# One stage of a six-stage decoder kernel: V products in four runs, logarithms of norms by 128-row products

## The chip, the cores and the metric

One core of one Trainium2 chip runs the whole program. The metric is the device time of one execution in microseconds (us). TensorE is called PE below, VectorE DVE, ScalarE ACT, GpSimd POOL, and SyncE, which issues the DMAs, SP.

## What is computed

The reference is a decoder with two layers over x of shape 8 x 512 x 256 in float32. Each of its six parts is followed by a layer norm of x plus the part's output. The change lies in the fourth (stage 3, counted from 0), a causal attention over a window of 128 keys with 16 heads of 16 numbers:

```
g    = x Wg^T + bg, v = x Wv^T + bv              # split into 16 heads
corr = (g_i . g_j) / (|g_i| |g_j| + 1e-8)
corr = (corr * mask + 1) / 2                     # mask: j <= i and j >= i - 128
fitness = 1 / (denom * sum(1 / denom)), denom = mean_j(corr) + 0.5
out  = softmax_j(corr * fitness, masked) v, then Wo and bo
x    = layernorm(x + out)
```

## The kernel before

**Stages.** Six stages run one after another, each over the eight rows of the batch. A row has four tiles (QT = 4) of 128 tokens. Stage 3 is `windowed_attention`. Its five engines each run their own instruction stream, in order, and meet at semaphores.

**Steps.** A row has 32 steps. Step s works on a pair of heads p = s // 4 and on query tile qt = s % 4, against the key tile before and its own: 256 keys, and 128 for qt = 0. The streams of the rows overlap: `iteration(b)` runs 32 steps, and what is late in row b - 1 is done in the first steps of row b. Rows 1 to 6 are a loop on each engine.

**What a step does.** `dots` (L2172) multiplies 16 rows of `eT`, the unit vectors of a head, for two heads. The row groups of the 128 partitions hold four heads, 32 partitions each: 16 numbers, and in the 17th a quarter of the logarithm of the norm, which takes the part of the 1e-8 through a tanh. `log_norms` (L2164), once in four steps, spreads that logarithm: for each of two heads it multiplies a 17-row slice of the matrix `l1a_pick` (ones in partitions 16, 48, 80, 112, zeros elsewhere) with the same 17 partitions of `eT`, 512 columns wide, so that all 128 output partitions get the logarithm of each key's norm, in the banks `LB[0]` and `LB[1]`. ACT's `tanh` (L2342) reads it, POOL masks (L2565, L2569), DVE's `corrs` (L2449) multiplies with the dots and sums, POOL masks again. Ten steps later ACT takes the exponential (L2355), eleven steps later PE transposes it (L2187), and twelve steps later ACT or DVE copies the transposed tile into `probsT` (L2300, L2302).

**V products.** `values` (L2200) multiplies, for a group of four heads (gr), `probsT` with V. It runs over four key tiles k, in 16 matmuls, which are 32 instructions, one 32-column block of the array for each head, all into bank `Z`. It starts at step 20, 28, 4 and 12 (`VALUE_STEP` 20, then each eight steps), when the copies of the eight steps of the group are there. One step later ACT copies `Z` to `z_raw` (`copy_z`, L2365). V of the next row comes through `v_next` and is moved to `L.v` by POOL (`move_values`, L2586) in step 14, four tiles one after another. V has a 17th column of ones, so that `Z` also holds the sums of the probabilities.

**The end of a row.** For each half of the heads SP writes the sums to DRAM and loads them spread over 128 partitions (`write_sums`, L2093, L2095), DVE inverts them (`invert`, L2473, steps 1 and 17), SP writes and loads them again in eight DMAs (`write_inverse`, L2100, L2107), POOL multiplies (`normalise`, L2593, steps 8 and 21), PE multiplies with Wo (`output_item`, L2243, items o0 and o1 in steps 23 and 25), DVE adds the residual (L2479, steps 24 and 26) and takes moments (step 27), POOL the inverse deviation (L227, step 28), DVE the result (L215, step 30).

**Order.** Which item PE runs at which step is written by hand in the table `AT`. The items are t (transposes of tokens, L2208), g and v (projections, L2219), E (transposes of unit vectors, L2228), s (sums for the fitness, L2235) and o. They share the banks 6 and 7 in turn. Within a step PE does the log norms, the dots of the step before, the V products, the items and the transposes. No planner is at work; each wait is on a count that the code computes.

Of the kernel before, what the change touches and what calls it, by code (L numbers as in the profile page):

```python
# [23 lines left out]
ALU = mybir.AluOpType  # L24
# [3 lines left out]
P = 128  # L28
T = 512
# [18 lines left out]
def wait_positive(eng, s, value):  # L48
    if not isinstance(value, int) or value > 0:
        eng.wait_ge(s, value)  # L50
# [428 lines left out]
def build(nc, a, out, layers=(0, 1, 2, 3, 4, 5)):  # L479
    NB = a["x"].shape[0]  # L480
    ET = mybir.EngineType
    with ExitStack() as root:
# [80 lines left out]
        bring(3, "l1a_wo", t, 4, D)  # L563
        bring(3, "l1a_pick", t, P)
        bring(3, "l1a_bg", t, D)
# [1388 lines left out]
        def windowed_attention(l):  # L1954
# [7 lines left out]
            CORRS, TANHS, PROBS = 32, 8, 8  # L1962
            EXP_LAG, TURN_LAG, COPY_LAG, VALUE_STEP, Z_STEP = 10, 11, 12, 20, 21
            with nc.cleanup_on_exit():
# [37 lines left out]
                def head_rows(p, j):  # L2002

                    return 32 * (2 * (p % 2) + j)
# [9 lines left out]
                def wait_copies(eng, b, s):  # L2014

                    for e in range(2):
# [5 lines left out]
                AT = {0: ["t0"], 1: ["t1"], 2: ["s7"], 3: ["g0"], 4: ["E3"], 5: ["g1"], 6: ["s0"], 10: ["s1"], 14: ["s2"], 15: ["E0"], 16: ["v0"],  # L2022
                      18: ["s3"], 19: ["v1"], 21: ["E1"], 22: ["s4"], 23: ["o0"], 25: ["o1"], 26: ["s5"], 28: ["E2"], 30: ["s6"]}
                NEXT = ("t0", "t1", "g0", "g1", "v0", "v1", "E0", "E1", "E2")
# [60 lines left out]
                with nc.Block() as block:  # L2085
# [64 lines left out]
                    def _(pe):  # L2150
# [5 lines left out]
                        def log_norms(b, p):  # L2156

                            if p % 2 == 0:
                                e, n = (0, p // 4 + 1) if p // 2 % 2 == 0 else (1, p // 4 + 1)
                                pe.wait_ge(eT_copied[e], b * 2 + n)  # L2160
                            wait_positive(pe, tanh_done, b * STEPS + QT * p)
                            for j in range(2):
                                r = head_rows(p, j)
                                nc.tensor.matmul(LB[j], w["l1a_pick"][r:r + d + 1, :], eT[r:r + d + 1, p // 2, :], start=True, stop=True).then_inc(lb_ready, 1)  # L2164

# [23 lines left out]

                        def values(b, gr):  # L2190

                            wait_copies(pe, b, 8 * gr + 7)
                            wait_positive(pe, z_copied, b * G + gr)
                            if gr == 0:
                                pe.wait_ge(v_moved, b * QT + QT)
                            for k in range(QT):
                                n = min(2 * P, T - k * P)
                                for i in range(4):
                                    h = 4 * gr + i
                                    last = nc.tensor.matmul(Z[32 * i:32 * i + 32, k * P:k * P + n], L.v[:, k, 32 * h:32 * h + 32], probsT[:, gr % 2, i, 2 * P * k:2 * P * k + n],  # L2200
                                                            start=(k == 0), stop=(k == QT - 1), skip_group_check=True)
                            last.then_inc(values_done, 1)
# [57 lines left out]
                        def iteration(b):  # L2260
                            for s in range(STEPS):
                                if s % QT == 0 and present(b, s):
                                    log_norms(b, s // QT)
                                if present(b, s - 1):
                                    dots(b, s - 1)
                                if s % 8 == VALUE_STEP % 8 and present(b, s - VALUE_STEP):
                                    if s >= VALUE_STEP:
                                        values(b, (s - VALUE_STEP) // 8)
                                    else:
                                        values(b - 1, (s + STEPS - VALUE_STEP) // 8)  # L2270
                                for name in AT.get(s, []):
                                    if exists(b, name):
                                        item(b, name)
                                if present(b, s - TURN_LAG):
                                    transposes(b, s - TURN_LAG)
# [14 lines left out]
                    def copy_probsT(eng, e, b, s):  # L2290
                        p, qt = place(s % STEPS)
                        c0 = first_col(s)
                        x0, gr, i = 2 * P * qt - P + c0, p // 2, 2 * (p % 2)
                        eng.wait_ge(probsT_ready, b * STEPS + s + 1)
                        if p % 2 == 0 and qt < 3:
                            wait_positive(eng, values_done, b * G + (gr if s >= 0 else gr - G) - 1)
                        out = probsT[:, gr % 2, i:i + 2, x0:x0 + 2 * P - c0]
                        in_ = TB.rearrange("p (j c) -> p j c", j=2)[:, :, c0:2 * P]
                        if e == 0:
                            nc.scalar.activation(out, in_, ACT.Copy).then_inc(probsT_copied[0], 1)  # L2300
                        else:
                            nc.vector.tensor_copy(out, in_).then_inc(probsT_copied[1], 1)  # L2302
# [12 lines left out]
                    def _(act):  # L2315
# [6 lines left out]
                        def value(b, c):  # L2322
                            wait_ready(act, b, f"v{c}")
                            wait_positive(act, v_moved, b * QT + QT)
                            nc.scalar.activation(v_next[:, 2 * c:2 * c + 2, :], bank_of(b, f"v{c}").rearrange("p (t d) -> p t d", t=2), ACT.Copy).then_inc(v_copied, 1)
# [33 lines left out]
                        def copy_z(b, gr):  # L2359

                            act.wait_ge(values_done, b * G + gr + 1)
                            wait_positive(act, sums_written[gr // 2], b * 16)
                            if gr < 2:
                                wait_positive(act, z_normed, b * G - G + gr + 1)
                            nc.scalar.activation(z_raw[:, gr, :], Z, ACT.Copy).then_inc(z_copied, 1)  # L2365
# [37 lines left out]
                    def _(dve):  # L2403
# [89 lines left out]
                        def iteration(b):  # L2493
                            for s in range(STEPS):
# [25 lines left out]
                                if present(b, -1):  # L2520
                                    if s == 1:
                                        invert(b - 1, 0)
                                    if s == 17:
                                        invert(b - 1, 1)
                                    if s in (24, 26):
                                        add(b, (s - 24) // 2)
                                    if s == 27:
                                        moments(b - 1)
                                    if s == 30:
                                        dve_result(nc, dve, L, b - 1)  # L2530
# [17 lines left out]
                    def _(pool):  # L2548
# [31 lines left out]

                        def move_values(b):
                            pool.wait_ge(v_copied, b * 2 + 2)
                            wait_positive(pool, values_done, b * G)
                            for k in range(QT):
                                apart(pool, L.passed["pool"])
                                nc.gpsimd.tensor_scalar(L.v[:, k, :].rearrange("p (h c) -> p h c", c=32)[:, :, 0:d],  # L2586
                                                        v_next[:, k, :].rearrange("p (h c) -> p h c", c=d), 1.0, 1.0, ALU.mult, ALU.mult).then_inc(v_moved, 1)

# [8 lines left out]
                        def iteration(b):  # L2597
                            for s in range(STEPS):
# [13 lines left out]
                                if present(b, 0) and s == 4:  # L2612
                                    half_logs(b, 3)
                                if present(b, 0) and s == 14:
                                    move_values(b)
                                if present(b, -1):
                                    if s == 8:
                                        normalise(b - 1, 0)
                                    if s == 21:
                                        normalise(b - 1, 1)  # L2620
                                    if s == 28:
                                        pool_rstd(nc, pool, L, b - 1)
                                if present(b, 0) and s == 29:
                                    if isinstance(b, int) and b == 0:
                                        pool.wait_ge(bias_made, 1)
                                    pool_bias(nc, pool, L, b)
# [45 lines left out]
def lay_out(inputs):  # L2672
# [50 lines left out]
    a["l1a_bo"] = rows(i["L1_attn_bo"])  # L2723
    pick = np.zeros((128, 128), np.float32)
    pick[16::32] = 1
    a["l1a_pick"] = pick
    W1, Ws1 = i["L1_ffn_W1"], i["L1_ffn_Ws1"]
# [45 lines left out]
```

## Time and profile before

| what | value |
|---|---|
| median of 3 runs | 4765.73 us (4765.1 to 4799.81) |
| the profiled execution | 4772.24 us |
| its span, first to last instruction | 4770.4 us |
| TensorE clock granted, mean | 0.906 |
| PE busy | 4157.3 us, 87% |
| DVE busy | 2374.9 us, 50% |
| ACT busy | 1769.2 us, 37% |
| POOL busy | 1205.8 us, 25% |

The profile divides the span in 40 slices of 119.3 us. Busy time is the time in which an engine executes; matmuls overlap one another, and their ends are modelled. The granted clock is the share of TensorE's full 2.4 GHz that the chip allows, either all of it or one half; a value between is a mean over time. The profile names instructions by line of the kernel and by the arrays they write and read. Here `arena` stands for most of the working memory of the stage (`eT`, `probsT`, `z_raw`, `inverse`), `weights_odd` for the buffer that holds `l1a_pick`, the weights, `corr` and `v_next`, and `bank` for all PSUM banks.

### The profile page before, as it was taken

Reading aid. Unit: us, or ns where it says so; the run is one execution under the profiler, and the core shown is the slowest. Engines: PE = TensorE matmul, PEld = TensorE weight load, DVE = VectorE, ACT = ScalarE, POOL = GpSimd, SP = SyncE. Lnnn points to the kernel's source line nnn. Section 1 sums busy time; section 2 is a strip of 40 time slices with the busy share of each in tenths; the row PEclk is TensorE's granted clock in tenths of the full one; section 3 lists DMA queues with packets and bytes.
Section 4 is the critical chain, followed back from the end, with each engine's and each line's share of the span. In section 5 each row is a group of like instructions: output and inputs, shape, how many; then the busy total and the mean of one; then the engine's idle time right before and its main releaser. Section 6 shows DMA issues by size and latency. Waiting matters only on the chain. (4 is left out here: it accounts for less than half of the span.)

```text
span 4770.4 us, 71932 instructions
## 1 busy us (share of the span) xinstructions
PE 4157.3 (87%) x20364; PEld 2512.6 (53%) x20364; DVE 2374.9 (50%) x6374; ACT 1769.2 (37%) x4341; POOL 1205.8 (25%) x2195
## 2 busy tenths in 40 slices
PE   7888888888889887878877989888699999699998
PEld 4555555454444445656664555554333333487877
DVE  4444444553554556556444555554366665334343
ACT  4333333443443431110114666655165555211111
POOL 2222222332332323323224555554100000000000
PEclk9999999999999998889886777776699999899999
DMA  1000000001100100000001100000544442000000
GB/s 61 14 14 13 14 5 9 13 10 60 33 16 16 33 9 30 13 26 13 26 9 39 33 23 28 23 27 25 151 114 112 104 99 72 30 18 22 14 26 14
DMA packets 132762, 168.46 MB, mean 35 GB/s; under 512 B 20852, under 2 KB 95476, under 8 KB 131700
## 3 DMA queue, kind: packets, MB, share of 16 engines
q1 hardware_dynamic: 132600, 166.73, 12.1%
q8 instruction: 50, 0.82, 0.1%
q14 instruction: 112, 0.92, 0.1%
HBM read 114.71 MB, written 51.38 MB: 35 GB/s over the span
## 5 line engine op out<-in xcount | busy, mean ns | idle before, releaser
L344 POOL TENSOR_SCALAR arena<-arena 128x512 f32<-128x512 f32 (+3 forms) x800 | 465.8, 585 | 1318.3 <-DVE arena L456 1254.8
L435 ACT ACTIVATE arena<-bank,arena 128x512 f32<-128x512 f32 (+3 forms) x768 | 440.2, 579 | 285.1 <-DVE arena L452 281.7
L452 DVE TENSOR_REDUCE arena<-bank 128x1 f32<-128x512 f32 (+3 forms) x768 | 415.7, 547 | 227.5 <-PE bank L379 138.3
L388 PE MATMUL bank<-consts,arena 128*128 128x128 f32 x2304 | 388.7, 287 | 135.7 <-DVE arena L425 101.0
L1309 DVE TENSOR_REDUCE arena<-bank 128x1 f32<-128x512 f32 x512 | 339.6, 688 | 212.7 <-PE bank L1082 207.1
L227 POOL TENSOR_TENSOR small<-small,consts 128x4 f32<-128x4 f32 x48 | 48.8, 1017 | 1453.3 <-DVE small L207 1440.9
L388 PEld LDWEIGHTS bank<-consts,arena 128*128 128x128 f32 x2304 | 247.5, 141 | 305.9 <-POOL arena L344 166.0
L1236 ACT ACTIVATE arena<-bank 128x512 f32<-128x512 f32 x512 | 295.8, 597 | 291.9 <-PE bank L1093 277.8
L375 PE MATMUL bank<-arena 64*128 64x512 f32 (+3 forms) x1536 | 360.4, 536 | 9.5 <-ACT arena L435 7.6
L1498 PE MATMUL bank<-experts_parts 128*128 128x512 f32 x1440 | 352.2, 395 | 14.9 <-DVE experts_parts L1620 14.3
L156 ACT ACTIVATE arena<-bank 128x512 f32<-128x512 f32 (+1 forms) x152 | 90.8, 597 | 723.8 <-PE bank L126 318.4
L423 ACT ACTIVATE arena<-bank 128x512 f32<-128x512 f32 (+3 forms) x384 | 187.8, 489 | 340.6 <-PE bank L388 340.2
L1498 PEld LDWEIGHTS bank<-experts_parts 128*128 128x128 f32 x1440 | 272.1, 190 | 76.7 <-issue 14.5
L398 PE MATMUL bank<-arena 128*64 128x512 f32 (+3 forms) x1536 | 273.3, 498 | 15.3 <-DVE arena L425 13.5
L1732 PE MATMUL bank<-arena_parts 128*128 128x512 f32 x1152 | 279.5, 405 | 6.9 <-DVE weights_even L1884 6.9
L157 DVE TENSOR_SCALAR arena<-bank 128x512 f32<-128x512 f32 (+1 forms) x152 | 104.9, 690 | 353.6 <-PE bank L126 328.8
L2172 PE MATMUL bank<-arena 16*128 16x256 f32 (+1 forms) x1024 | 219.5, 514 | 57.4 <-DVE weights_odd L2449 56.5
L194 DVE TENSOR_TENSOR hbuf<-bank,residual 128x256 f32<-128x256 f32 x128 | 54.4, 425 | 423.7 <-PE bank L176 423.7
L1093 PE MATMUL bank<-arena_parts 50*128 50x512 f32 x512 | 241.2, 499 | 22.4 <-ACT arena L1236 17.5
L1082 PE MATMUL bank<-arena_parts 48*128 48x512 f32 x512 | 246.0, 518 | 15.9 <-DMA arena_parts<-l1x_k_rows 12.8
L1732 PEld LDWEIGHTS bank<-arena_parts 128*128 128x128 f32 x1152 | 225.7, 197 | 57.8 <-DVE weights_even L1884 9.9
L2449 DVE SCALAR_TENSOR_TENSOR weights_odd<-arena,bank 128x256 f32<-128x256 f32 (+1 forms) x512 | 177.3, 383 | 149.9 <-PE bank L2172 108.4
(259 smaller groups left out, 7417.7 us busy)
## 6 DMA issues: line engine op xcount, KB each, us to landing
tokens_after<-result SPq DMA_DIRECT2D x40, 512.0 KB, 3.2
tokens<-tokens_after SPq DMA_DIRECT2D x40, 512.0 KB, 4.1
residual<-tokens_after SPq DMA_DIRECT2D x40, 512.0 KB, 3.9
l1x_q_rows<-arena_parts SPq DMA_DIRECT2D x24, 512.0 KB, 3.8
l1x_k_rows<-arena_parts SPq DMA_DIRECT2D x24, 512.0 KB, 3.8
arena_parts<-l1x_q_rows SPq DMA_DIRECT2D x64, 192.0 KB, 4.6
arena_parts<-l1x_k_rows SPq DMA_DIRECT2D x64, 192.0 KB, 5.0
arena<-l1a_inverse_rows SPq DMA_DIRECT2D x128, 64.0 KB, 2.0
```

The source lines that it names most:

```text
L344: nc.gpsimd.tensor_scalar(pr, pr, A.rinv[:, u:u + 1], 1.0, ALU.mult, ALU.mult).then_inc(A.probs_ready, 1)
L375: last = nc.tensor.matmul(S[:, 0:nk], A.query(pair, j, qt), A.keys(pair, j)[:, 0:nk], start=True, stop=not A.causal)
L388: last = nc.tensor.transpose(A.TB[u % 2][:, k * P:(k + 1) * P], A.probs[:, u % P_SLOTS, k * P:(k + 1) * P], A.ident)
L398: last = nc.tensor.matmul(A.Z[pair % 2][64 * j:64 * j + 64, c0:T], A.value(pair, j, k), A.probsT[:, pair % 2, j, k, c0:T], start=(k == 0), ...
L435: nc.scalar.activation(A.probs[:, u % P_SLOTS, 0:nk], A.S[u % PAIR_BANKS][:, 0:nk], ACT.Exp, bias=A.negmax[:, u:u + 1], accum_out=A.sums[: ...
L452: nc.vector.tensor_reduce(A.negmax[:, u:u + 1], A.S[u % PAIR_BANKS][:, 0:nk], AX, ALU.max, negate=True).then_inc(A.negmax_ready, 1)
L1082: nc.tensor.matmul(S[turn_of(UNITS * g + i)], q_stack[rows, tile, qt * P:(qt + 1) * P], k_stack[rows, tile, :], start=True, stop=True).the ...
L1093: nc.tensor.matmul(ST[n % 2], k_stack[rows, tile, k * P:(k + 1) * P], q_stack[rows, tile, :], start=True, stop=True).then_inc(stT_ready, 1)
L1236: nc.scalar.activation(probsT[:, turn_of(n // G), i % G, :], ST[n % 2], ACT.Exp, scale=d ** -0.5).then_inc(exp_done, 1)
L1309: nc.vector.tensor_reduce(negmax[g % 2][:, qt, column:column + 1], S[turn_of(n)], AX, ALU.max, negate=True).then_inc(max_done, 1)
L1498: last = nc.tensor.matmul(bank, wa, xa, start=(n == 0), stop=(n == len(parts) - 1))
L1732: last = nc.tensor.matmul(banks[m % RING][:], xa, wa, start=(n == 0), stop=(n == len(parts) - 1))
```

## The change

`l1a_pick` grows from 128 x 128 to 128 x 4 x 128: selector j has ones in partition 32 j + 16 alone. `log_norms` multiplies all 128 partitions of the selector with all 128 of `eT`, so that the zeros take the other heads out. `values` gets a key tile k and does its 4 matmuls alone; the four key tiles of a group run in steps 18, 20, 22 and 24 (and each eight later), each waiting only for the copies that it reads, the first also for the copy of `Z` of the group before. `values_done` counts key tiles, so its waiters multiply by four. `copy_z` comes in step 25. POOL moves V one tile at a time, in steps 11, 13, 15 and 17. Items o0 and o1 go to steps 25 and 27, `invert` to 4 and 20, `normalise` of the second half to 23, the adds to 26 and 28, moments to 28, the inverse deviation to 29, the result to 31, the residual's bias to 30.

```diff
-        bring(3, "l1a_pick", t, P)
+        bring(3, "l1a_pick", t, 4, P)
...
-            EXP_LAG, TURN_LAG, COPY_LAG, VALUE_STEP, Z_STEP = 10, 11, 12, 20, 21
+            EXP_LAG, TURN_LAG, COPY_LAG, VALUE_STEPS, Z_STEP = 10, 11, 12, (18, 20, 22, 24), 25
...
-                      18: ["s3"], 19: ["v1"], 21: ["E1"], 22: ["s4"], 23: ["o0"], 25: ["o1"], 26: ["s5"], 28: ["E2"], 30: ["s6"]}
+                      18: ["s3"], 19: ["v1"], 21: ["E1"], 22: ["s4"], 25: ["o0"], 26: ["s5"], 27: ["o1"], 28: ["E2"], 30: ["s6"]}
...
-                                r = head_rows(p, j)
-                                nc.tensor.matmul(LB[j], w["l1a_pick"][r:r + d + 1, :], eT[r:r + d + 1, p // 2, :], start=True, stop=True).then_inc(lb_ready, 1)
+                                nc.tensor.matmul(LB[j], w["l1a_pick"][:, 2 * (p % 2) + j, :], eT[:, p // 2, :], start=True, stop=True).then_inc(lb_ready, 1)
...
-                        def values(b, gr):
-
-                            wait_copies(pe, b, 8 * gr + 7)
-                            wait_positive(pe, z_copied, b * G + gr)
+                        def values(b, gr, k):
+
+                            wait_copies(pe, b, 8 * gr + 4 + min(k + 1, QT - 1))
+                            if k == 0:
+                                wait_positive(pe, z_copied, b * G + gr)
                             if gr == 0:
-                                pe.wait_ge(v_moved, b * QT + QT)
-                            for k in range(QT):
-                                n = min(2 * P, T - k * P)
-                                for i in range(4):
-                                    h = 4 * gr + i
...
+                                pe.wait_ge(v_moved, b * QT + k + 1)
+                            n = min(2 * P, T - k * P)
+                            for i in range(4):
+                                h = 4 * gr + i
...
-                            wait_positive(act, v_moved, b * QT + QT)
+                            wait_positive(act, v_moved, b * QT + 2 * c + 2)
...
-                            if gr < 2:
-                                wait_positive(act, z_normed, b * G - G + gr + 1)
+                            if gr == 0:
+                                wait_positive(act, z_normed, b * G - G + 2)
...
-                        def move_values(b):
-                            pool.wait_ge(v_copied, b * 2 + 2)
-                            wait_positive(pool, values_done, b * G)
-                            for k in range(QT):
...
+                        def move_values(b, k):
+
+                            pool.wait_ge(v_copied, b * 2 + k // 2 + 1)
+                            wait_positive(pool, values_done, (b * G - 1) * QT + k + 1)
...
-    pick = np.zeros((128, 128), np.float32)
-    pick[16::32] = 1
-    a["l1a_pick"] = pick
+    pick = np.zeros((128, 4, 128), np.float32)
+    for j in range(4):
+        pick[32 * j + 16, j] = 1
+    a["l1a_pick"] = pick.reshape(128, 512)
```

## Rows read from the trace of the kernel before

**Rows 1.** The page: span; clock and DMA in 40 slices; one DMA issue, median landing.

```profile
span 4770.4 us, 71932 instructions
...
PEclk9999999999999998889886777776699999899999
DMA  1000000001100100000001100000544442000000
...
arena<-l1a_inverse_rows SPq DMA_DIRECT2D x128, 64.0 KB, 2.0
```

**Rows 2.** Stretches of time: length, busy by engine, granted clock, DMA share, GB/s.

```profile
2545.00:3345.00 800.00, 703.57 (x3948) 423.59 (x3944) 419.64 (x1726) 473.33 (x1207) 426.17 (x1009) 0.72 0.08 25
2971.09:2980.52 9.43, 8.78 (x56) 5.79 (x59) 5.36 (x26) 7.25 (x20) 5.58 (x16) 1.00 0.17 55
3166.76:3183.08 16.32, 16.26 (x56) 10.18 (x59) 5.31 (x26) 7.45 (x19) 5.21 (x14) 0.50 0.11 33
2848.65:2859.93 11.28, 9.62 (x42) 5.33 (x44) 8.55 (x30) 9.71 (x22) 9.24 (x17) 0.50 0.00 0
2848.50:2878.00 29.50, 27.70 (x124) 15.98 (x124) 15.54 (x60) 20.27 (x50) 18.93 (x43) 0.50 0.01 1
2878.60:2892.30 13.70, 11.86 (x98) 7.41 (x98) 9.08 (x39) 10.65 (x28) 7.54 (x17) 1.00 0.13 40
2892.30:2895.70 3.40, 3.00 (x7) 2.47 (x8) 1.13 (x5) 0.33 (x1) 2.86 (x8) 0.50 0.00 0
3309.00:3345.00 36.00, 17.17 (x110) 9.79 (x108) 6.69 (x18) 9.32 (x22) 3.90 (x6) 0.55 0.12 32
```

The engines stand in the order PE, PEld (weight loads), DVE, ACT, POOL.

**Rows 3.** Timeline of PE in stage 3: start, length (us), engine, line, operation.

```profile
2837.30 0.86 PE L2164 MATMUL bank<-arena,weights_odd 17*128 17x512 f32 x2
2837.31 0.85 PE L2172 MATMUL bank<-arena 16*128 16x256 f32 x4
...
2838.51 1.72 PE L2200 MATMUL bank<-arena 128*32 128x256 f32 x32
...
2841.61 1.99 PE L2219 MATMUL bank<-weights_odd,xT 128*128 128x256 f32 x8
2843.44 0.60 PE L2187 MATMUL bank<-consts,arena 128*128 128x128 f32 x4
2843.97 0.70 PE L2172 MATMUL bank<-arena 16*128 16x256 f32 x4
2844.60 0.39 PE L2235 MATMUL bank<-arena 128*128 128x8 f32 x2
...
2857.71 1.22 PE L2164 MATMUL bank<-arena,weights_odd 17*128 17x512 f32 x2
2857.99 1.22 PE L2172 MATMUL bank<-arena 16*128 16x256 f32 x4
...
2859.71 3.21 PE L2200 MATMUL bank<-arena 128*32 128x256 f32 x32
...
2873.15 3.78 PE L2219 MATMUL bank<-weights_odd,xT 128*128 128x256 f32 x8
```

**Rows 4.** Waits in stage 3, PE's and ACT's: total us, times, longest.

```profile
PE bank L2172 <- DVE weights_odd L2449: 56.5, 82, 3.0
PE bank L2243 <- POOL arena L2593: 9.6, 7, 1.7
...
ACT arena L2342 <- PE bank L2164: 113.0, 64, 6.9
ACT arena L2365 <- PE bank L2200: 35.7, 19, 5.3
```

**Rows 5.** Timelines of DVE, SP's queue and POOL: the end of one row's second half.

```profile
2974.19 0.30 DVE L2473 RECIPROCAL arena<-arena 128x32 f32<-128x32 f32 x1
...
2976.07 3.58 SPq L2107 DMA_DIRECT2D arena<-l1a_inverse_rows  x8
...
2985.59 2.49 POOL L2593 TENSOR_TENSOR arena<-arena 128x512 f32<-128x512 f32 x2
```

More of the change, by code:

```diff
@@ L2188, in transposes @@
                             last.then_inc(probsT_ready, 1)
-                        def values(b, gr):
-                            wait_copies(pe, b, 8 * gr + 7)
-                            wait_positive(pe, z_copied, b * G + gr)
+                        def values(b, gr, k):
+                            wait_copies(pe, b, 8 * gr + 4 + min(k + 1, QT - 1))
+                            if k == 0:
+                                wait_positive(pe, z_copied, b * G + gr)
                             if gr == 0:
-                                pe.wait_ge(v_moved, b * QT + QT)
-                            for k in range(QT):
-                                n = min(2 * P, T - k * P)
-                                for i in range(4):
-                                    h = 4 * gr + i
-                                    last = nc.tensor.matmul(Z[32 * i:32 * i + 32, k * P:k * P + n], L.v[:, k, 32 * h:32 * h + 32], probsT[:, gr % 2, i, 2 * P * k:2 * P * k + n],
-                                                            start=(k == 0), stop=(k == QT - 1), skip_group_check=True)
+                                pe.wait_ge(v_moved, b * QT + k + 1)
+                            n = min(2 * P, T - k * P)
+                            for i in range(4):
+                                h = 4 * gr + i
+                                last = nc.tensor.matmul(Z[32 * i:32 * i + 32, k * P:k * P + n], L.v[:, k, 32 * h:32 * h + 32], probsT[:, gr % 2, i, 2 * P * k:2 * P * k + n],
+                                                        start=(k == 0), stop=(k == QT - 1), skip_group_check=True)
                             last.then_inc(values_done, 1)
@@ L2265, in iteration @@
                                     dots(b, s - 1)
[L2266 to L2270, printed above, removed]
+                                for k, first in enumerate(VALUE_STEPS):
+                                    if s % 8 == first % 8 and present(b, s - first):
+                                        if s >= first:
+                                            values(b, (s - first) // 8, k)
+                                        else:
+                                            values(b - 1, (s + STEPS - first) // 8, k)
                                 for name in AT.get(s, []):
@@ L2295, in copy_probsT @@
                         if p % 2 == 0 and qt < 3:
-                            wait_positive(eng, values_done, b * G + (gr if s >= 0 else gr - G) - 1)
+                            wait_positive(eng, values_done, (b * G + (gr if s >= 0 else gr - G) - 1) * QT)
                         out = probsT[:, gr % 2, i:i + 2, x0:x0 + 2 * P - c0]
@@ L2359, in copy_z @@
                         def copy_z(b, gr):
-                            act.wait_ge(values_done, b * G + gr + 1)
+                            act.wait_ge(values_done, (b * G + gr + 1) * QT)
                             wait_positive(act, sums_written[gr // 2], b * 16)
-                            if gr < 2:
-                                wait_positive(act, z_normed, b * G - G + gr + 1)
+                            if gr == 0:
+                                wait_positive(act, z_normed, b * G - G + 2)
                             nc.scalar.activation(z_raw[:, gr, :], Z, ACT.Copy).then_inc(z_copied, 1)
@@ L2520, in iteration @@
                                 if present(b, -1):
-                                    if s == 1:
+                                    if s == 4:
                                         invert(b - 1, 0)
-                                    if s == 17:
+                                    if s == 20:
                                         invert(b - 1, 1)
-                                    if s in (24, 26):
-                                        add(b, (s - 24) // 2)
-                                    if s == 27:
+                                    if s in (26, 28):
+                                        add(b, (s - 26) // 2)
+                                    if s == 28:
                                         moments(b - 1)
-                                    if s == 30:
+                                    if s == 31:
                                         dve_result(nc, dve, L, b - 1)
@@ L2579, in half_logs @@
                                                     1.0, 1.0, ALU.mult, ALU.mult).then_inc(half_copied, 1)
-                        def move_values(b):
-                            pool.wait_ge(v_copied, b * 2 + 2)
-                            wait_positive(pool, values_done, b * G)
-                            for k in range(QT):
-                                apart(pool, L.passed["pool"])
-                                nc.gpsimd.tensor_scalar(L.v[:, k, :].rearrange("p (h c) -> p h c", c=32)[:, :, 0:d],
-                                                        v_next[:, k, :].rearrange("p (h c) -> p h c", c=d), 1.0, 1.0, ALU.mult, ALU.mult).then_inc(v_moved, 1)
+                        def move_values(b, k):
+                            pool.wait_ge(v_copied, b * 2 + k // 2 + 1)
+                            wait_positive(pool, values_done, (b * G - 1) * QT + k + 1)
+                            apart(pool, L.passed["pool"])
+                            nc.gpsimd.tensor_scalar(L.v[:, k, :].rearrange("p (h c) -> p h c", c=32)[:, :, 0:d],
+                                                    v_next[:, k, :].rearrange("p (h c) -> p h c", c=d), 1.0, 1.0, ALU.mult, ALU.mult).then_inc(v_moved, 1)
                         def normalise(b, c):
@@ L2613, in iteration @@
                                     half_logs(b, 3)
-                                if present(b, 0) and s == 14:
-                                    move_values(b)
+                                if present(b, 0) and s in (11, 13, 15, 17):
+                                    move_values(b, (s - 11) // 2)
                                 if present(b, -1):
@@ L2618, in iteration @@
                                         normalise(b - 1, 0)
-                                    if s == 21:
+                                    if s == 23:
                                         normalise(b - 1, 1)
-                                    if s == 28:
+                                    if s == 29:
                                         pool_rstd(nc, pool, L, b - 1)
-                                if present(b, 0) and s == 29:
+                                if present(b, 0) and s == 30:
                                     if isinstance(b, int) and b == 0:
```

## The prediction

> **What bounds the kernel now.** The page comes first: 4770.4 us of span, and a TensorE clock that is near full in most slices and 0.6 or 0.7 in slices 22 to 28 [rows 1]. Stage 3 is 800 us of them. The stretches of time come next (groups of steps are cut where ScalarE starts their first tanh): TensorE (PE) is busy 703.57 of these 800 us, ScalarE 473, VectorE 420, GpSimd 426, at a granted clock of 0.72 [rows 2]. As the clock has two levels, 1.2 and 2.4 GHz, 0.72 means (1 - 0.72) x 2 x 800 = 448 us at the lower. The stage is bound by TensorE with a half clock for more than half of the time.
>
> What half the clock costs: the same four steps (s = 16 to 19, two V projections among them) took 9.43 us at full clock in one row of the batch and 16.32 us at half in another [rows 2], so 6.9 / 16.3 = 0.42 of the time at half clock is lost. In a light group (s = 8 to 11, no projection) at half clock, 11.28 us, ScalarE was busy 9.71: there at most 1.57 us or 0.14 is lost. I take 0.35, nearer to the upper end, because PE is busy 0.94 over a whole half-clock stretch of 29.5 us [rows 2].
>
> What the engine did before the clock moved: in those 29.5 us it ran 16-row and 17-row products, transposes and one run of 32 V products of 32 columns each; none raised the clock. Eight 128x128 products of 256 columns at 2873.15 came next [rows 3], and from 2878.6 the clock was full [rows 2]. This is what the first part of the change bears on.
>
> **Part 1, logarithms by 128 rows.** There are 64 such calls (8 rows x 8), each two matmuls, four instructions of 512 columns. Before, both matmuls use different row groups and run beside each other, and beside the dots: from the first log instruction to the next work, dots included, 1.21 us at full clock (2837.30 to 2838.51) and 2.00 at half (2857.71 to 2859.71) [rows 3]. After, they fill all rows and must follow one another. The nearest row with as many columns (4 x 512 = 8 x 256) over 128 rows is a projection item: 1.99 us at full clock, 3.78 at half. The next work starts 1.83 us after the first (2841.61 to 2843.44), so 0.16 of it overlaps; at half I take off 0.2, which leaves 3.58 [rows 3]. Behind them the dots take 0.63 (2843.97 to the next at 2844.60) and, a run being 1.22 instead of 0.70, some 1.13. So 2.46 against 1.21 is 1.25 us more at full clock, and 4.71 against 2.00 is 2.7 more at half. If all ran at full clock it would be 64 x 1.25 = +80 us; each one at half costs 1.45 more. If logs fall evenly on the L us that stay at half clock, that is 64 x 1.45 x L/800 = 0.116 L.
>
> Some of it fills idle time. PE itself waited 56.5 us for VectorE before dots [rows 4], and one step in four has a log ahead of them: -14 us (between 0 and -56). ScalarE already waits 113.0 us for the logs [rows 4]; that wait grows by about 0.7 us each, and ScalarE's busy 473 of 800 us absorbs it while PE is the bound. The selector matrix grows from 64 to 256 KB; it is loaded in the stage before, where the DMA digits are 0 or 1 [rows 1]: nothing.
>
> **Part 2, V products in four runs.** The same 32 instructions; per group three more starts, 8 rows x 4 groups x 3 = 96. A start costs nothing if the next kind of work runs into its tail; at most the tail that a run shows, 1.99 - 1.83 = 0.16 to 0.2 us, doubled where neighbours cannot overlap. I take 0.15: +14 us (0 to +40). In exchange ScalarE's in-order copy of Z, which sat 35.7 us waiting for the end of a run [rows 4], waits for eight instructions instead of 32, and the 1.7 to 3.2 us in which no dots are issued [rows 3] are cut up: -5 us, no more, since it is another engine's idle time. The Trainium skill, TensorEngine Tiling (Array Packing), section Key Properties, says that changing the tiling mode drains the engine; if every start cost a whole 0.3 us by it, the part would be +29. No row isolates a drain: dots after transposes follow without visible idle time.
>
> The four GpSimd moves of V become single ones at s = 11, 13, 15, 17. They are the same instructions, each behind a wait for one V run that PE has issued a step earlier; GpSimd is busy 426 of 800, so nothing. First V run two steps earlier needs only the copies of s = 5 (done at step 17), the same one-step distance as now. The new wait of the first run on the Z copy one step before: ScalarE runs ahead of PE, nothing, and up to 0.6 us x 32 = 19 if it does not.
>
> **Part 3, the tail of a row moves.** The Z copy comes four steps later, the reciprocal of the sums three, the normalisation two, output items two. Today in one row: reciprocal 2974.19, eight loads issued until 2979.65, each landing 2.0 us later, normalisation 2985.59 [rows 1, 5]. From reciprocal to the last landing are 7.5 us; four steps now, three then, which are some 7.3 us at full clock. From Z copy to reciprocal it is three steps as well, for two small DMAs of about 2 us each by the same landing. Both are just enough. PE's wait for the normalisation was 9.6 us in 7 cases [rows 4]; it may double: within +10, I put 0. The queue of SP holds these DMAs in the old order; the sums of half 0, which stood behind the store, now follow it. Adds and moments share step 28: 0.7 us in a burst on VectorE, whose slack covers it. If that cover is gone, 8 x 0.7 = 6 us.
>
> **Part 4, the clock.** It gives back 0.35 x (448 - L). How large is L after? Every four steps now hold one run of 128-row products as long as that projection item. Groups with projections or outputs should stay at full clock. In the five lighter groups of a row I allow one half-clock stretch of the shortest kind seen, 3.4 us [rows 2]: 5 x 8 x 3.4 = 136, and the draining end (0.55 over 36 us, 32 us at half) stays: L = 168, say 170. Bounds: 0 and 448.
>
> **Sum.** +80 - 14 + 14 - 5 = +75; clock -157 + 0.35 L; logs at half +0.116 L; together -82 + 0.47 L. At L = 170: -2 us. The profiled execution took 4772.24 us and would take 4770; the median of the three runs is 4765.7, 6.5 lower, which gives **4763 us**. The change pays about what it earns; it breaks even at L = 176. About 1% (48 us) is what a measurement of this kernel can tell from no change: L under 73 is faster than that, L over 279 slower.
>
> **Rivals.**
> - The clock stays full nearly throughout, L = 40: -82 + 19 = -63, 4703 us. For it: the full stretch of 13.7 us had PE busy only 0.87 of it [rows 2], and the long runs at 1.99 us recur every 10 us. Against: between two log runs there are some 7.5 us of just such work as ran at half for 29.5 us. Chance 0.30.
> - The clock rises behind each log run and falls before the next, because at full clock a run takes 1.83 us instead of 3.58 and is followed by the same light work. In the light groups half the time stays low, L = 330: +73, 4839 us, slower. Its place is s = 6 to 15 and 20 to 24, its price 0.47 us for each us at half clock, and it decides from L = 279. For it: a 3.4 us stretch at half with PE busy 3.00 [rows 2]. Chance 0.18.
> - The 128 rows do nothing to the clock: L = 448, +128, 4894 us. Against it stands that PE was busy 16.26 of 16.32 us at half clock [rows 2], so being busy did not raise it, and that full-array products did. The Trainium skill, TensorE: Matmul & The Clock Gate, section What's actually happening, ties the clock to how busy the engine has recently been and its advice is to avoid idle gaps; by that rule wider products in an engine already busy change nothing. The rows quoted disagree with it, so it keeps a chance of 0.10.
> - The forecast, L between 73 and 279: 0.42.
>
> **Numbers.** Faster 0.30, within 1% 0.42, slower 0.28. Cases of both signs hold most, so the forecast's own range is 4718 to 4813. The range of 8 in 10 runs from 4685 (L = 0) to 4840 (L = 330); the third rival and the worst of the unknown costs (+40 for the runs' starts, +19 for the Z copy) on top of a low clock are left out.
>
> **What the profile after would show.** Granted clock of the stage 0.88 or more for the forecast, 0.97 for the first rival, under 0.8 for the second, 0.72 for the third. The log group with 128 rows: four instructions in about 1.9 us at full clock, none beside the dots. V runs of eight in about 0.5 us. ScalarE's wait for the logs near 160 us, for V products near 10. Every group that shows its clock full and still takes over 12 us without output items would tell that another engine has become the bound. Wrong would be the forecast above all if the log products overlap after all, or if the waits for dots grow beyond 60 us.

## The result

The changed kernel took 4728.16 us (median of 10 runs, 4709.43 to 4740.02), the kernel before 4771.63 (10 runs, 4756.89 to 4799.86). The ratio on record is 0.9888, with a 95% interval of 0.9865 to 0.9911: faster by 1.1%. It is not the quotient of the two medians, which is 0.9909 and lies inside that interval. The profiled execution took 4734.59 us against 4772.24.

In the table and below, "stage" is the stretch from ScalarE's first tanh to its last in stage 3. Its time at half clock is worked out as 2 x (1 - granted clock) x length, the clock being one or one half. The clock is printed to 0.01, so each such time is good to about 8 us. This is the row for the kernel before (stretches of time: length, then busy time of PE, weight loads, DVE, ACT, POOL, then granted clock, DMA share, GB/s):

```profile
2545.80:3307.30 761.50, 684.70 (x3832) 413.06 (x3832) 411.30 (x1700) 462.44 (x1182) 420.72 (x999) 0.72 0.08 24
```

The same for the kernel after, and under it steps 8 to 11 and 12 to 15 of one row of the batch:

```profile
2550.05:3267.10 717.05, 659.92 (x3824) 373.28 (x3822) 422.00 (x1695) 457.19 (x1181) 418.21 (x999) 0.90 0.09 26
2931.09:2944.50 13.41, 10.53 (x54) 5.16 (x54) 9.52 (x31) 10.21 (x24) 9.22 (x18) 0.75 0.00 0
...
2944.50:2953.76 9.26, 8.41 (x58) 4.38 (x58) 5.49 (x24) 6.37 (x17) 6.12 (x17) 1.00 0.00 1
```

The stage lost 44.5 us, the whole execution 37.6; the stage also began 4.3 us later, and its start lies anywhere from 2545.5 to 2565.2 us in the runs below, though in the other stages only the load of the larger selector matrix changed. Half-clock time fell from 0.56 x 761.5 = 426 us to 143 (added up over the 64 groups of four steps it is 420 and 150). Of what is left, 67 us sit in steps 8 to 11, the same light group that ran at half clock before [rows 2]; steps 0 to 3, 12 to 15 and 28 to 31 have 22 to 24 each, steps 16 to 23 none.

TensorE's timeline after (start, length, line), to be read against [rows 3]:

```profile
2874.32 1.88 PE L2163 MATMUL bank<-arena,weights_odd 128*128 128x512 f32 x4
2876.13 0.70 PE L2171 MATMUL bank<-arena 16*128 16x256 f32 x4
2876.76 0.64 PE L2199 MATMUL bank<-arena 128*32 128x256 f32 x8
...
2936.43 0.83 PE L2171 MATMUL bank<-arena 16*128 16x256 f32 x4 [2.52 <-DVE weights_odd L2449]
...
2941.31 3.07 PE L2163 MATMUL bank<-arena,weights_odd 128*128 128x512 f32 x4
```

A log run takes 1.81 us at full clock from its start to the dots (2874.32 to 2876.13), and nothing runs beside it any more. From its start to the work behind the dots are 2.44 us, against 1.21 before [rows 3]. A V run of eight is busy 0.64 us, against 1.72 / 4 = 0.43 for a quarter of the old run. At 2936.43 TensorE has waited 2.52 us for VectorE; the clock falls there, at 2936.9, and is full again from 2943.7, while the next log run is under way. A wait of 2.5 us stands there in each of rows 1 to 6.

Its waits in the stage (total us, times, longest), and in a fence of its own one of ScalarE's, against [rows 4]:

```profile
PE bank L2171 <- DVE weights_odd L2449: 38.2, 44, 2.5
...
PE bank L2242 <- POOL arena L2593: 0.2, 1, 0.2
```

```profile
ACT arena L2342 <- PE bank L2163: 162.8, 64, 6.2
```

### The profile page after: what moved, and what is told of

It reads as the page before. It is cut to its first block and busy times, and to the rows that moved or that the text cites. A ratio compares the mean times of both kernels' runs of the same rounds, so it can differ in the third digit from the quotient of the medians.

```text
span 4732.8 us, 72083 instructions
## 1 busy us (share of the span) xinstructions
PE 4142.7 (88%) x20364; PEld 2477.9 (52%) x20364; DVE 2388.6 (50%) x6374; ACT 1764.6 (37%) x4341; POOL 1207.4 (26%) x2195
## 5 line engine op out<-in xcount | busy, mean ns | idle before, releaser
L2342 ACT ACTIVATE arena<-bank,arena 128x256 f32<-128x256 f32 (+1 forms) x512 | 201.2, 453 | 162.8 <-PE bank L2163 162.8
```

## The experiments

All ratios are to the kernel before. e1 to e4 were measured together, then e5 to e7, then e8 to e10 (e9 is the kernel after once more), then e11 and e12, these two on another chip than e1 to e10. Stage, clock and half-clock time come from one profiled execution each; the two of the kernel after differ by 2 and 15 us. Where an expectation names a clock of 0.86 for the kernel after or 0.81 for e6, it is that of the fixed stretch from 2545 to 3345 us, which reads lower than the stage alone.

| kernel | ratio (95%) | stage us | clock | at half, us |
|---|---|---|---|---|
| before | 1 | 761.5 | 0.72 | 426 |
| after | 0.9888 (0.9865 to 0.9911) | 717.1 | 0.90 | 143 |
| e1 logs only | 1.0074 (1.0052 to 1.0096) | 791.1 | 0.82 | 285 |
| e2 V and tail only | 1.0011 (0.9979 to 1.0044) | 761.7 | 0.71 | 442 |
| e3 64 rows | 1.0171 (1.0120 to 1.0222) | 836.7 | 0.74 | 435 |
| e4 17 rows twice | 1.0114 (1.0061 to 1.0167) | 808.9 | 0.72 | 453 |
| e5 log of step 8 twice | 0.9957 (0.9931 to 0.9982) | 750.8 | 0.87 | 195 |
| e6 one V run | 1.0023 (1.0000 to 1.0045) | 777.1 | 0.82 | 280 |
| e10 two V runs | 0.9971 (0.9941 to 1.0002) | 734.6 | 0.87 | 191 |
| e7 projection g1 later | 1.0009 (0.9984 to 1.0034) | 777.6 | 0.83 | 264 |
| e8 normalisation later | 0.9886 (0.9856 to 0.9916) | 723.9 | 0.89 | 159 |
| e9 after again | 0.9889 (0.9835 to 0.9943) | 719.3 | 0.89 | 158 |
| e11 filler in step 10 | 0.9880 (0.9849 to 0.9911) | 713.1 | 0.93 | 100 |
| e12 filler and e8 | 0.9907 (0.9877 to 0.9937) | 722.9 | 0.90 | 145 |

**e1, the log products alone.** The kernel before, with the selector matrix and this:

```diff
-  nc.tensor.matmul(LB[j], w["l1a_pick"][r:r + d + 1, :], eT[r:r + d + 1, p // 2, :], ...)
+  nc.tensor.matmul(LB[j], w["l1a_pick"][:, 2 * (p % 2) + j, :], eT[:, p // 2, :], ...)
```

> The kernel before with only the selectors and the 128-row log products; V products in one run at step 20, nothing else moved. Theory A (the 128-row products raise the clock and that pays for them, the V part is nearly neutral): granted clock of the stage 0.84 to 0.88, total 25 to 45 us under the kernel before. Rival B (the V part and the moved tail bring the gain by shorter waits, the log products only cost): 40 us or more above the kernel before. Rival C (they need each other, the V run as one block leaves a gap in which the clock falls): clock near 0.80, within 15 us of the kernel before.

None of the three sizes came true in full. The clock rose to 0.82 (C had said 0.80), but the kernel became slower by 0.74%, 29.6 us in the stage. TensorE's timeline around a fall, steps 12 to 15 of one row, and under it the clock there:

```profile
3092.72 3.22 PE L2199 MATMUL bank<-arena 128*32 128x256 f32 x32
...
3097.51 0.66 PE L2186 MATMUL bank<-consts,arena 128*128 128x128 f32 x4 [0.45 <-DVE arena L2301]
3098.39 0.70 PE L2171 MATMUL bank<-arena 16*128 16x256 f32 x4 [0.22 <-DVE weights_odd L2448]
...
3102.51 3.62 PE L2163 MATMUL bank<-arena,weights_odd 128*128 128x512 f32 x4
```

```profile
3096.20:3099.60 3.40, 2.73 (x21) 1.80 (x20) 2.56 (x11) 2.50 (x7) 1.53 (x5) 1.00 0.03 7
3099.60:3106.40 6.80, 6.80 (x19) 3.29 (x19) 1.90 (x10) 2.20 (x6) 2.77 (x8) 0.50 0.01 3
```

The V run is over at 3095.9, and from 3096.2 the clock is full. What follows until the fall is dots, transposes and a small product, with short waits. The clock is full again from 3106.4, when the next log run has ended. In the kernel after, a part of the V products stands between these steps, and the same group kept the full clock (2944.50 to 2953.76 above), in six of the eight rows for all of it or all but 0.3 us.

**e2, V in four runs and the later tail, logs over 17 rows.**

```diff
-  nc.tensor.matmul(LB[j], w["l1a_pick"][:, 2 * (p % 2) + j, :], eT[:, p // 2, :], ...)
+  nc.tensor.matmul(LB[j], w["l1a_pick"][r:r + d + 1, 2 * (p % 2) + j, :], eT[r:r + d + 1, p // 2, :], ...)
```

> The kernel after with the log products over 17 rows again; V in four runs and the later tail of a row stay. Theory A: clock of the stage stays 0.70 to 0.74, total within 15 us of the kernel before, on the slow side if 96 more starts cost 0.16 us each. Rival B: most of the gain stays, 30 us or more under the kernel before. Rival C: clock near 0.76, 10 to 20 us under.

1.0011 and a clock of 0.71, as A said. So each part alone brings nothing or costs, and both together bring 1.1%. That is the mechanism of e1's theory C, that they need each other; neither run had the time that its own C gave.

**e3, log products over 64 rows.**

```diff
+  r = 64 * (p % 2)
+  nc.tensor.matmul(LB[j], w["l1a_pick"][r:r + 64, 2 * (p % 2) + j, :], eT[r:r + 64, p // 2, :], ...)
```

> The kernel after with log products over the 64 rows that hold both heads of the pair; the dots issued behind them lie in the other 64 rows and can run beside them. If the clock follows how much of the array the products fill (A), it lies between: 0.76 to 0.82, and the total 0 to 25 us above the kernel after. If it follows only how long TensorE is busy (D), the clock is that of the kernel after, 0.86, and the total falls by up to 64 x 0.6 = 38 us through the overlap.

```profile
2553.00:3389.70 836.70, 790.33 (x3825) 435.43 (x3824) 425.71 (x1696) 459.25 (x1181) 418.93 (x999) 0.74 0.08 22
```

```profile
3001.81 3.78 PE L2164 MATMUL bank<-arena,weights_odd 64*128 64x512 f32 x4
3005.52 1.22 PE L2172 MATMUL bank<-arena 16*128 16x256 f32 x4
```

The first row is the stage, the other two are TensorE's timeline at half clock: the run takes 3.71 us to the dots and nothing overlaps it. It streams the same columns in about the same time as over 128 rows, TensorE is busy more (790 of 837 us, 94%, against 92% in the kernel after), and the clock stays at 0.74 against 0.90. D falls. A missed both its clock (0.76 to 0.82) and its time: 1.7% slower than before, not 0 to 25 us above the kernel after. Half the rows did not bring half of the effect, but nearly none of it. This pair gives the price of half clock: 836.7 - 717.1 = 119.6 us, less 64 x 0.1 for the slightly longer runs, over 435 - 143 = 292 us: **0.39 us lost for each at half clock**, an estimate for kernels with wide log products, the slower log runs included.

**e4, 17-row log products issued twice.**

```diff
+  for turn in range(2):
+      last = nc.tensor.matmul(LB[j], w["l1a_pick"][r:r + d + 1, 2 * (p % 2) + j, :], eT[r:r + d + 1, p // 2, :], ...)
```

> The kernel after with 17-row log products, each issued twice into the same bank (one of the two is superfluous). TensorE is busy with them about as long as with the 128-row ones, 1.7 us against 1.8. A: the clock stays at 0.70 to 0.75 and the total is 40 to 100 us above the kernel after. D (busy time alone raises the clock): clock 0.84 or more and a total within 15 us of the kernel after.

```profile
2549.20:3358.10 808.90, 766.90 (x4076) 435.48 (x4074) 421.52 (x1696) 457.14 (x1181) 416.21 (x999) 0.72 0.08 23
```

Busy 95% of the stage, clock 0.72, 1.1% slower than before: A's clock, and its time at the upper end (the stage is 92 us longer than in the kernel after; the ratios give 108). The share of busy time does not go with the clock in these kernels; what does is whether the log products fill 128 rows.

**e6 and e10, V in one or two runs, everything else as in the kernel after.**

```diff
-  VALUE_STEPS, Z_STEP = (18, 20, 22, 24), 25
+  VALUE_STEPS, Z_STEP = (20, 20, 20, 20), 21      # e6
+  VALUE_STEPS, Z_STEP = (20, 20, 24, 24), 25      # e10
```

GpSimd's moves of V stand in steps 13 to 16 in e6, in steps 13 and 17 in e10.

> The kernel after with all four key tiles of a group in one V run at step 20, and copies of Z at step 21; 128-row logs and the later tail of a row stay. If the spreading of V over the steps keeps the clock up: clock of the stage 0.82 as with the logs alone, total 30 us or more above the kernel after. If it was the later tail of the row (output items, reciprocal, normalisation): total within 15 us of the kernel after, clock 0.86.

> The kernel after with V of a group in two runs of two key tiles each, in steps 20 and 24 (moves of V in steps 13 and 17, two each). One run at step 20 gave 1.0023 of the kernel before and a stage clock of 0.81, four runs 0.9888 and 0.86. If the even spreading is what counts: between the two, 0.993 to 0.999 and a clock of 0.83 to 0.85. If it is chance of where runs meet idle gaps: anywhere, and as good as the kernel after if the runs themselves cost (it has half of their starts).

One, two and four runs give 280, 191 and 143 us at half clock and a stage of 777.1, 734.6 and 717.1 us. Both runs came out as their first theories said, e10 with 0.9971 in the middle of its range. The spreading is the second half of the mechanism; that the copy of Z and the moves of V shift along with it was not tested apart. From one run to four the stage gains 60 us, of which 0.39 x 137 = 53 are the clock's. From e1 to e6, at nearly the same half-clock time (285 and 280), the stage gains 14 us: that is the later tail of a row. TensorE's wait for the normalisation goes from 9.7 us in e1 to 0.8 in e6, its wait for dots from 62.5 to 50.9. The ratios give 24 us for the same step, with an uncertainty of some 15.

**e5, the log run of step 8 twice.**

```diff
+  for turn in range(2 if p == 2 else 1):
+      last = nc.tensor.matmul(LB[j], w["l1a_pick"][:, 2 * (p % 2) + j, :], eT[:, p // 2, :], ...)
```

> The kernel after with the log products of the third head pair (step 8) issued twice into the same banks, so that the group of steps 8 to 11, the one group that runs at half clock in nearly every row, holds two runs of 128-row products. If the clock of that group follows the 128-row work in it (A): half-clock time of steps 8 to 11 falls from about 10 us a row to under 5, and 8 x (1.8 - 4) gives 5 to 20 us under the kernel after. If the clock falls for another reason (an idle gap behind step 8): half-clock time unchanged, 15 to 28 us above the kernel after.

0.7% slower than the kernel after, with 195 us at half clock. More 128-row work in the group did not help where it stood, directly behind the first; steps 8 to 11 held 74 us at half clock over the eight rows (67 in the kernel after), and the wait in front of step 10's dots (2.58 us) and the light steps behind it were as before. Its second theory, an idle gap, fits, but the excess of some 34 us over the kernel after is more than its 15 to 28.

**e7, the projection g1 moved into the light group** (`AT`: g1 from 5 to 9, E0 19, v1 20, E1 23, E2 29, and what feeds them).

> The kernel after with 128-row work moved, not added: the gene projection g1 goes from step 5 to 9, E0, v1, E1, E2 to 19, 20, 23 and 29, their copies, squares, lengths and half logs behind them. A: the half-clock time of steps 8 to 11 falls by more than half and nothing falls elsewhere, total 15 to 30 us under the kernel after. Against it: steps 4 to 7 lose the projection and drop to half clock instead, then within 10 us of the kernel after.

It lost all of the gain. Half-clock time of steps 8 to 11 fell only to 46 us, and the clock fell in other groups, as its "against" said: 84 us at half in steps 0 to 3, 57 in steps 4 to 7, 53 in steps 12 to 15. But the loss of 60 us in the stage is far outside the 10 us. I had not expected the balance of the kernel after to be that easily spoilt.

**e8, both normalisations out of step 8.**

```diff
-  if s == 8:
-      normalise(b - 1, 0)
+  if s in (12, 14):
+      normalise(b - 1, 0, (s // 2 - 6,))
```

> The kernel after, unchanged, as the base for the next two on the same chip: 0.985 to 0.991 of the kernel before under every theory.

> The kernel after with the two normalisations of the first half apart and later on GpSimd, one in step 12 and one in step 14 instead of both in step 8. In the kernel after they stand (2.49 us) beside VectorE's lengths in step 9, TensorE then waits 2.5 us for the correlations, and the clock is at half for the 10 us that follow, in rows 1 to 6. If that wait is what lets the clock fall (E): no such wait, half-clock time of steps 8 to 11 under 4 us a row, total 20 to 40 us under the kernel after. If the clock falls there because the group holds too little 128-row work (F): the wait goes (6 x 2 us at most) and the half-clock time stays, total 0 to 12 us under the kernel after.

No gain, 0.9886 beside 0.9889. TensorE's wait in step 10 only shrank, and steps 8 to 11 kept 51 us at half clock:

```profile
2946.16 0.70 PE L2171 MATMUL bank<-arena 16*128 16x256 f32 x4 [1.78 <-DVE weights_odd L2449]
```

VectorE's own lengths, 1.2 us and in order, make up the rest. As the wait did not go, this run does not decide between its two theories.

**e11 and e12, 128-row work put into that wait.** Two log products into the bank of the next item, which overwrites them, in step 10; e12 with e8's change.

```diff
+  if s == 10 and present(b, s):
+      fill(b, "s1")      # wait_bank, then two matmuls over 128 rows x 512 columns
   if present(b, s - 1):
       dots(b, s - 1)
```

> The kernel after, with two more 128-row products of 512 columns in step 10 of each row, ahead of the dots that wait 2.5 us there for VectorE; they go to the bank of the item that follows and are overwritten by it. They take 1.8 us of a wait of 2.5, so they cost TensorE's path nothing at full clock. If the clock of steps 8 to 11 falls because of what TensorE does in that wait (nothing), half-clock time of these steps goes from about 9 us a row to under 4, total 15 to 35 us under the kernel after. If the light steps behind it set the clock, whatever stands in the wait: half-clock time stays over 6 us a row, total from 5 under to 15 above the kernel after.

> As e11_fill_step_10, with the two normalisations of the first half in steps 12 and 14 as in e8_normalise_later, which had left a wait of 1.8 us in step 10: the same filler now takes all of it. First theory: half-clock time of steps 8 to 11 under 3 us a row and 20 to 45 us under the kernel after. Second: within 10 us of the kernel after.

```profile
2937.02 1.88 PE L2169 MATMUL bank<-arena,weights_odd 128*128 128x512 f32 x4
2939.69 0.70 PE L2177 MATMUL bank<-arena 16*128 16x256 f32 x4 [0.79 <-DVE weights_odd L2457]
```

```profile
2932.50:2943.70 11.20, 9.37 (x57) 4.44 (x56) 7.23 (x25) 9.71 (x23) 9.29 (x18) 1.00 0.00 0
```

```profile
2684.79:2699.57 14.78, 14.20 (x70) 8.71 (x70) 5.66 (x25) 7.83 (x21) 5.58 (x15) 0.77 0.03 5
```

The timeline shows the filler in the wait, the row under it steps 8 to 11 of that row of the batch in e11: full clock and 11.20 us, where the kernel after took 13.41 at 0.75. Over all eight rows these steps held 7 us at half clock instead of 67 and took 90.0 us instead of 106.2; in e12 they held 13. As many products directly behind the log run (e5) left 74. So what TensorE does in the wait decides over the clock of these steps, as the first theory said, and the place of the work counts, not only its amount.

But the totals did not follow: 0.9880 for e11 beside 0.9888. The stage is 713.1 us against 717.1 and 719.3, a gain of 4 to 6 us and not of 16, since the clock now falls elsewhere. Steps 0 to 3 took 10 us more than in the kernel after, and steps 16 to 19 another 10: in three rows they fell to half clock for part of their time, as in the row of the last fence (14.78 us at 0.77), where the kernel after took 11.50 at full clock. In e12 half-clock time is 145 us again; steps 12 to 15 hold 62 of them instead of 22. No version was found that beats the changed kernel beyond its interval.

## Why the prediction was right, and where it was not

**Right: the number of half-clock microseconds.** The forecast took L = 170 of 800 us; without the 32 of the draining end that is 138, and 143 was measured. The place was not right: it allowed 3.4 us in each of five lighter groups of a row, and 67 us stand in one of them and none in steps 16 to 23. The time of 4728 lies in the forecast's own range. **Right: the durations.** 1.83 us for a log run (1.81 measured), dots behind and not beside; 0.15 us for each further V start (0.64 - 0.43 = 0.21 by busy time, which makes 20 us for 96 of them; no run shows the 0.3 that its +29 used); ScalarE's wait for the logs near 160 us (162.8), TensorE's wait for dots under 60 (38.2). **Right: the small chance for the third rival.** The Trainium skill (TensorE: Matmul & The Clock Gate, section What's actually happening) ties the clock to how busy the engine has recently been. If busy is what this profile calls busy, the traces disagree: e4 and e3 are the direct test, 95% and 94% busy at 0.72 and 0.74, against 92% at 0.90 in the kernel after.

**Off: the sum, by some 40 us.** The forecast was no change (-2 us), with 0.30 for faster by more than 1%; measured are 1.1%, clear of no change. Four terms were mis-sized.

- *Part 1, the idle time that the logs fill, -14.* Nothing was filled in e1: TensorE's wait for dots was 62.5 us in the stage, against 55.7 before. The durations were right; 64 x (2.44 - 1.21) = 79 us and 7 us more of waiting are about the 85 that the logs cost below.
- *Part 3, the tail, priced at 0 and at most +10.* It earned 14 us (e1 to e6), 2 of them the clock's. I expected TensorE's wait for the normalisation to double; it went from 9.6 us [rows 4] to 0.2, since output items now come two steps later. I had compared the three steps with the DMAs' 7.5 us and overlooked that the items move as well.
- *Part 4, the price of half clock.* The forecast had 0.35 for the kernel before, and 0.35 + 0.116 = 0.47 for one with wide log products. The measured 0.39 is to be set beside the 0.47. For the kernel before I estimate 0.42, from the lengths of its 48 groups of four steps in rows 1 to 6 against their half-clock times, each of the eight groups with a level of its own. So the two prices lie close together, and the forecast, which let the light group pull the first one down, gave too little back for the time that the kernel before spent at half clock.
- *Part 2, V in four runs, +14 - 5.* Beside its starts it has an effect on the clock that the prediction did not have at all. I asked only whether a V run raises the clock, and saw in [rows 3] that it does not. I did not ask how long TensorE is left with light work when its V products all stand in one place. Of the 283 us of half clock that went, e6 and e1 show that the logs took about 141 and the spreading 137. L was right by its number, which was luck: the reason given for it, log runs alone, held for half of it. With the logs alone it was 285, and the forecast's formula without its V part (-91 + 0.47 L) would then have said +43, where e1 measured +30.

Together, in the stage: the logs cost 29.6 + 0.39 x 141 = 85 us (forecast 80 - 14 = 66), the clock gave back 0.39 x 283 = 110 (forecast 0.35 x 426 - 0.47 x 143 = 82), the tail gave 12 (0), and V in four runs beside the clock gave 7 (cost 9). 85 - 110 - 12 - 7 = -44, measured -44.5; the forecast's terms make -7 with the same half-clock times. That the measured column adds up is no test, since each of its terms is taken from the same differences. The prices come from single profiled executions, so each is good to a few us. For V beside the clock not even the sign is sure: e2, with the tail's gain and 16 us more at half, leaves a cost of 6 for it.

**Of the rivals,** the first, full clock nearly throughout, has the nearer time (4703), but not its L of 40; the second named the right place, steps 6 to 15, where 89 of the remaining 150 us are, but not its size. That the clock rises with one part and stays up only with the other stood in none of them.

**Still open:** why a small move such as e7 brings back most of the half-clock time. The traces show in which groups the clock falls, and that it falls behind waits and light steps, but none of them says how far any one group is from falling.

## What to carry to other kernels

Where TensorE is busy and still at half clock, look at how many of its rows the products fill: widening a padded product costs its lost overlap (here 85 us) and can earn it back through the clock, at 0.39 us for each us at half. Here such work paid only when it was spread evenly, and adding it moved the fall of the clock to other steps (e11, e12). The same V products gave 280, 191 or 143 us of half clock in one, two or four runs, and each part of this change alone would have been thrown out.

## What the runs showed of the hardware

- Runs of the same number of columns over 64 and over 128 rows take the same time (1.91 and mostly 1.81 us at full clock), and only the second kind kept the clock up. The 17-row products overlap each other and the 16-row dots [rows 3]; the 64-row ones did not overlap dots in the other 64 rows.
- VectorE's small operation on 128x64 numbers took 1.10 us while GpSimd's normalisation ran beside it and ended with it, and 0.20 us without it, in each of rows 1 to 6. In the kernel after (DVE and POOL):

```profile
2933.42 2.49 POOL L2593 TENSOR_TENSOR arena<-arena 128x512 f32<-128x512 f32 x2
...
2934.86 1.10 DVE L2421 TENSOR_SCALAR arena<-arena 128x64 f32<-128x64 f32 x1
```

and in e8, where the normalisation is elsewhere:

```profile
2945.33 0.20 DVE L2421 TENSOR_SCALAR arena<-arena 128x64 f32<-128x64 f32 x1
```

The Trainium skill (SBUF — State Buffer, section Terms) says that VectorE and GpSimd arbitrate for a shared pair of ports, held for a full instruction, while the loser is blocked. These rows agree: VectorE's operation is longer by 0.90 us and ends within 0.05 us of GpSimd's pair.
